# Block masks of the attention scores: four 32 by 32 diagonal products in place of one identity product

### What is the reference?

```python
# layer 0 attention (layer 1 has the same mask, and strided global keys beside it)
mask = (j <= i) & (i - j <= 128)
scores = einsum('bqhd,bkhd->bhqk', q, k) * scale
scores = where(mask, scores, -inf)          # finfo.min in layer 0
probs  = softmax(scores, axis=-1)
out    = einsum('bhqk,bkhd->bqhd', probs, v) @ wo
```

### What does the change do?

The one mask product of a fill, 128 by 128 with the identity, becomes four products of 32 by 32. Product h takes rows and columns 32h to 32h + 31 of the array, the matching 32 by 32 block of the identity, partitions 32h to 32h + 31 of the mask table, and the same partitions of the bank. Each has as many moving columns as the one product had (128 or 256). The 38 mask products of `exp` become 152; the masks of `max_` stay.

```diff
                 for at, w, first, lo, hi in masks:
-                    o = b[:, at:at + HG * w].rearrange("p (a c) -> p a c", a=HG)[:, :, first:first + KB * (hi - lo)]
-                    mm = pe.matmul(o.rearrange("p a (b c) -> p a b c", c=KB), identb, mask_e[:, :, lo:hi],
-                                   start=False, stop=True, skip_group_check=True)
+                    for h in range(4):
+                        own = slice(KB * h, KB * (h + 1))
+                        o = b[own, at:at + HG * w].rearrange("p (a c) -> p a c", a=HG)[:, :, first:first + KB * (hi - lo)]
+                        mm = pe.matmul(o.rearrange("p a (b c) -> p a b c", c=KB), identb[own, own], mask_e[own, :, lo:hi],
+                                       start=False, stop=True, skip_group_check=True)
                 mm.then_inc(s_sfill, 1)
```

### What does the profiler show before the change?

How to read it: one execution, slowest core, us unless ns; L and a number is a source line. 1 busy time by engine, 2 the same in 40 slices (tenths; PEclk the granted TensorE clock), 3 DMA queues, 4 the chain that set the end, 5 groups by cost and what they waited for, 6 DMA issues and landing times.

```text
span 171.3 us, 5593 instructions; the slowest of 8 cores (166.9 to 171.3 us)
## 1 busy us (share of the span) xinstructions
PE 143.6 (84%) x2303; PEld 94.0 (55%) x2303; DVE 128.1 (75%) x374; ACT 86.0 (50%) x193; POOL 83.0 (48%) x132
## 2 busy tenths in 40 slices
PE   4679996859999997795969499689999999998960
PEld 1145443535577886584868278335565667684310
DVE  4306889995628477899999977998996576588864
ACT  3011835873245543574548357954986543651320
POOL 1387499990792947355447805950040020352540
PEclk9999999995589999999999969999999999999876
DMA  5999600000000000000000000000000000000001
GB/s 137 255 193 416 241 5 0 6 6 0 6 4 0 4 4 4 0 0 0 4 0 2 0 4 0 0 4 0 6 4 4 2 4 4 4 4 15 0 15 33
DMA packets 2749, 5.94 MB, mean 35 GB/s; under 512 B 410, under 2 KB 1690, under 8 KB 2460
## 3 DMA queue, kind: packets, MB, share of 16 engines
q1 hardware_dynamic: 2292, 4.96, 9.5%
q10 hardware_dynamic: 432, 0.62, 1.4%
HBM read 5.32 MB, written 0.26 MB: 33 GB/s over the span
## 4 chain that ended last, share of the span: by engine, by line
PE 56%; DVE 27%; issue 6%; DMA 5%; ACT 3%; POOL 1%; SPq 1%; DVEq 0%; ACTq 0%
PE banks L604 9%; PE banks L542 7%; PE banks L580 6%; DMA in_front<-w_front 5%; PE banks L738 4%; DVE nrm L924 4%; DVE maxima L978 3%; PE banks L552 3%; DVE acc L1147 3%; PE banks L695 2%; DVE k_blocks L970 2%; DVE moe_hidden L1136 2%; PE banks L490 2%; PE banks L747 2%; PE banks L585 2%
## 5 line engine op out<-in xcount | busy, mean ns | idle before, releaser
L978 DVE TENSOR_REDUCE maxima<-banks 128x3 f32<-128x480 f32 (+1 forms) x48 | 27.2, 594 | 10.2 <-PE banks L552 8.6
L830 ACT ACTIVATE probs<-banks 128x512 f32<-128x512 f32 (+1 forms) x36 | 20.3, 584 | 21.6 <-PE banks L585 21.5
L1282 POOL TENSOR_TENSOR moe_hidden_pair<-moe_hidden,moe_hidden_pair 128x512 f16<-128x512 f32 x16 | 18.2, 1155 | 13.1 <-ACT moe_hidden_pair L761 13.0
L1236 POOL TENSOR_SCALAR ve<-mv 128x2 f32<-128x2 f32 (+1 forms) x16 | 3.1, 193 | 43.0 <-DVE mv L1017 31.0
L542 PE MATMUL banks<-k_blocks,k_q_rows 96*32 96x480 f16 (+2 forms) x256 | 19.5, 324 | 4.0 <-DVE maxima L978 2.7
L604 PE MATMUL banks<-probs,v_blocks 128*32 128x128 f32 (+3 forms) x448 | 18.1, 245 | 0.0
L604 PE MATMUL banks<-probs,own_sum 128*32 128x128 f32 (+3 forms) x448 | 17.3, 239 | 0.0
L761 ACT ACTIVATE k_q_rows<-banks 96x512 f16<-96x512 f32 (+1 forms) x20 | 11.3, 587 | 7.8 <-PE banks L562 5.9
L580 PE MATMUL banks<-k_q_rows,k_blocks 104*128 104x128 f16 (+3 forms) x224 | 14.9, 207 | 0.4 <-ACT k_q_rows L761 0.4
L695 PE MATMUL banks<-m_pair,moe_hidden_pair 128*128 128x128 f16 x192 | 13.5, 225 | 1.3 <-POOL moe_hidden_pair L1282 1.2
L695 PEld LDWEIGHTS banks<-m_pair,moe_hidden_pair 128*128 128x128 f16 x192 | 12.1, 102 | 3.4 <-issue 1.9
(11 more groups left out here) (177 smaller groups left out, 324.4 us busy)
## 6 DMA issues: line engine op xcount, KB each, us to landing
in_m<-w_m SPq DMA_DIRECT2D x2, 1024.0 KB, 13.4
in_dense<-w_dense SPq DMA_DIRECT2D x1, 612.0 KB, 11.2
in_rope<-w_rope ACTq DMA_DIRECT2D x1, 512.0 KB, 5.4
in_we<-w_we SPq DMA_DIRECT2D x1, 512.0 KB, 15.3
in_second<-w_second SPq DMA_DIRECT2D x1, 328.0 KB, 14.8
in_front<-w_front SPq DMA_DIRECT2D x1, 322.0 KB, 8.5
in_masks<-w_masks SPq DMA_DIRECT2D x1, 264.0 KB, 9.4
xin<-x_dram SPq DMA_DIRECT2D x2, 128.0 KB, 4.3
```

The lines of the kernel that those rows point to most:

```text
L830: act.activation(probs[:, n_fill % 3, 0:n], bank(2 + n_fill % 2)[:, 0:n], ACT.Exp, scale=SCALE).then_inc(s_exp, 1)
L978: dve.tensor_reduce(mx[:, J, PB * f:PB * f + n], bank(n_fill % 2)[:, 0:WIN * n].rearrange("p (a b) -> p a b", a=n), AX.X, ALU.max).then_in ...
L1282: pool.tensor_tensor(hp[:, u % 2, 1], hs[:, u % 2], hp[:, u % 2, 0], ALU.subtract).then_inc(s_hlo, 1)
```

### What were the times without the change?

| | |
|---|---|
| time, median of 3 runs | 174.41 us (172.68 to 175.73) |
| profiled execution's own time | 173.12 us |
| its span on the slowest core | 171.3 us (the eight cores: 166.9 to 171.3) |
| busy: TensorE, its weight loads | 143.6 us (84%), 94.0 us (55%) |
| busy: VectorE, ScalarE, GpSimd | 128.1 us (75%), 86.0 us (50%), 83.0 us (48%) |
| chain that ended last, by engine | TensorE 56%, VectorE 27%, issue 6%, DMA 5%, ScalarE 3% |
| L585, mask products of `exp`: 256 columns x18, 128 columns x20 | 293 ns and 226 ns of one |
| L580, score products of `exp` | x224, 207 ns of one |

### Faster or slower?

Run time went up by 3.2%.

The kernel with the change took 178.31 us (median of 5 runs, 177.47 to 179.09), the one before 173.24 us (median of 5, 172.37 to 175.73). The ratio is 1.0317, 95% interval 1.0230 to 1.0403. By the medians it is 5.07 us slower; the ratio compares only the runs in the faster of two states that executions of a program fall into, so it is not the quotient of the two medians (1.029).

The account below looks back on a forecast made before the run. The prediction took TensorE to bound layer 1's attention; 16 x 0.25 = 4.0 us plus 20 x 0.05 = 1.0 us made 5 us, of which some 4.3 reach the end: 178.7 us, range 175.0 to 182.5.

Parts of the forecast that it names:

- TensorE sets the pace of the attention: Layer 1's attention: TensorE is busy 35.59 of 36 us at full clock, so added mask cost is mostly paid at the end.
- Nothing is saved by smaller products: Mask products: four small ones have as many moving columns each, so even side by side they stream no faster than one.
- A change of shape costs about 0.1 us: TensorE's queue: each switch of tile shape between successive products costs about 0.1 us.
- A stagger of 0.05 us per mask: Each mask: the staggered issue of the four small products adds about 0.05 us.
- Twenty of the 36 fills pay a change already and lose only the stagger: Fills leading into column-tiled products: their switch only moves ahead of the mask, so they lose 20 x 0.05 = 1.0 us.
- The sum: All 36 fills: 4.0 us from 16 before whole-array work plus 1.0 us from the other 20, 5 us of queue.
- 4.3 of 5 us reach the end: Whole kernel: some 4.3 of the 5 us lengthen it, because TensorE idles a little in layer 0.
- The strongest way to the other side: Small products start in early-drained array parts, no switch ahead, 20 fills save their later one: about 174 us; no separate chance.

### Why was the prediction right?

The main cause of the measured 5.07 us: TensorE pays about 0.1 us whenever the tile shape of its products changes, and the 32 by 32 masks put one more change into every fill of scores that column-tiled products (32 columns of the array) follow, and two more into every fill that whole-array work follows. Layer 1's attention, from its first to its last score product, went from 32.85 to 35.49 us on this account. A single small product per mask, with the other three left out, stretches it to 35.32 us and the kernel to 178.19 us against 173.24 before, while four whole-array mask products stretch layer 1's attention only to 33.45 us. The number of products is not the cause; the shape is.

- **TensorE sets the pace of the attention: right.** After the change it is busy 35.50 of the 35.50 us from the first to the last score product of layer 1, at full clock, and this stretch grew by 2.64 us on every core. The distances between starts add up to it. On core 3, the 17 masks inside the stretch start 0.09 us later each (1.57 us); the whole-array work behind six of them starts another 0.106 later (0.64 us), and what follows the other eleven another 0.014 (0.16 us). The last 0.29 us lie one step further, in 32-bit products directly behind a small mask: the distance from them to the next product grew from 0.22 or 0.27 us to 0.33 in three places, and by 0.03 in a fourth. Why these take longer was not tried.
- **Nothing is saved by smaller products: right.** They have as many moving columns each. The four start within 0.01 us of each other, and still the queue is held longer than by the one they replace, in every kind of fill.
- **A change of shape costs about 0.1 us: right.** From whole-array scores into the small mask it measured 0.08 to 0.10 us, from the small mask to whole-array work 0.106 (113 ns became 219). The Trainium skill, "TensorEngine Tiling (Array Packing)", section Tiling Modes, says that changing the tiling mode, not just the tile, drains TensorE. The traces agree that a change delays what follows: across one, the weights of the next product start to load at most 0.005 us before it starts, and between products of like shape at least 0.03 us before (medians over layer 1, before and after). Not every difference in the printed shape is a change: 104 and 128 rows by 128 columns go together, and so do 96 and 128 rows by 32 columns.
- **A stagger of 0.05 us per mask, because the four start one after another: mis-sized.** From the first to the fourth small product's start it is 0.01 us, so a fill with whole-array work behind it lost 0.20 us and not 0.25.
- **Twenty of the 36 fills pay a change already and lose only the stagger: this step failed.** The prediction's sum took a 32 by 32 tile and the 128 by 32 tiles of the value products for one shape, so that the change of shape would only move from behind the mask to ahead of it. They are two: column-tiled products start 0.218 us after a small mask of 256 columns, as late as whole-array work does (0.219). When the four mask products were made 128 by 32, that distance fell to 0.120 us, and layer 1's stretch from 35.49 to 34.49. So these fills lost about 0.11 us each, not 0.05. The prediction had named this as what would make it worse, but its sum left it out.
- **The sum: right by luck in its parts.** For 16 fills that whole-array work follows and 20 others it forecast 16 x 0.25 + 20 x 0.05 = 5.0 us of queue; measured it is about 15 x 0.20 + 21 x 0.11 = 5.3, one term too high and the other too low. (Of the sixteen fills, one is followed by products of a single row, which paid their change of shape before as well: 0.200 us, then 0.218.)
- **4.3 of 5 us reach the end: not settled.** Layer 1 paid 2.64 us, and in layer 0, where TensorE idles for 0.6 to 3.2 us, its busy time grew by about 2.4 us on cores at full clock. Together that is 5.0 us, near the measured 5.07. But the interval of the ratio allows 4.0 to 7.0 us, and the clock moves single stretches by a microsecond or more: the median core's tail behind the last score product went from 19.0 to 17.5 us for the same work. So the runs do not tell how much of layer 0's part reached the end.
- **The strongest way to the other side**, that the small products start early in parts of the array that are already drained, did not happen: the mask starts later in every kind of fill.

### What carries over to other kernels?

Before splitting a product into small tiles, look at the tile shapes ahead of it and behind it in TensorE's queue, and count the changes of shape, not the products: here each cost about 0.1 us, as much as streaming 256 columns, while three further small products cost 0.01 us. A short product is best given the shape of its neighbours, even if most of the array then multiplies zeros. Read such a price from the distance between starts in a stretch where TensorE is never idle and keeps its full clock; the whole kernel's time can hide a microsecond of it.

### What did the runs show of the hardware that was not expected?

- 32 by 32 and 128 by 32 tiles count as two shapes: 0.218 us from a mask of 256 columns to 128 by 32 or 96 by 32 products when it is of 32 by 32 tiles, 0.120 when it is of 128 by 32 tiles.
- Four 32 by 32 products on the diagonal start 10 ns apart in all, and so do four of 128 by 32; four of the whole array start 80 to 90 ns apart in all.
- In these traces weights are loaded ahead only within a shape. Ahead of the mask, the load started 0.04 us before the product when the mask was of the whole array, and with it (0.002 us) when it was of 32 by 32 tiles; for the 32-bit whole-array products behind the mask it was 0.111 and 0.002 us (medians over layer 1 of all cores).
- The granted clock moved more time than some of the differences under study. The tail behind the last score product took 17.5 us on core 1 with a mean granted clock of 0.89, and 20.5 us with 0.77, for the same products. In layer 1's stretch, where TensorE is idle for less than 0.1 us, every core of the five profiles showed the full clock. The lower of the two levels, 1.2 of 2.4 GHz, came in parts where TensorE's work has gaps, such as this tail, where it is busy 10.8 of 17.5 us. Which kernel got it early in the tail did not follow from the mask's cost.
